# A fused metaformer block on one core: the order of three DVE operations and one wait

### What does this kernel compute?

```python
# conv part, run on the image and on its transpose, the two results summed
t  = ln(x_tokens, ln0)                      # after a plain layernorm over channels
y1 = ln(t, ln1)
t  = t + (sigmoid(y1) * y1) @ W_out.T       # silu
y2 = ln(t, ln2)
wht = y2 @ W_whiten.T
k  = square(relu(wht @ W_key.T))            # 128 -> 512
t  = t + sigmoid(wht @ W_recep.T) * (k @ W_value.T)
x  = x + out1 + out2                        # x1 in the kernel
# expert part: the experts choose tokens
logits = ln(x_tokens) @ gate_w.T + gate_b   # 64 experts
vals, idx = top_k(softmax over tokens, 8)   # per expert and image
x[idx] += expert_ffn(sum_k vals * ln(x)[idx]) * vals
```

### What was edited?

On DVE, the scaling of the third layernorm (`scale_rows(2, ...)`, L608) goes ahead of x1's sum (L629). The silu product (L617) stood behind the wait for the logits; it now stands ahead of that wait and waits for the tanh alone. The statistics of the first layernorm are split: the first half stays ahead of the silu product, the second half comes behind it and behind the logits' wait, ahead of the maximum. The signal for these statistics comes with the second half.

```diff
--- before.py
+++ after.py
@@ -600,7 +600,8 @@
                         source_ready(k + 1)
                     for g in range(h * GROUPS // 2, (h + 1) * GROUPS // 2, 2):
                         last = nc.vector.bn_stats(st[n][:, g:g + 2, :].rearrange("p a s -> p (a s)"), pair(src, g))
-                last.then_inc(stats_ready[n], 1)
+                if 1 in halves:
+                    last.then_inc(stats_ready[n], 1)
 
             def scale_rows(n, dst, src, u):
 
@@ -621,6 +622,10 @@
                 if real(f) and not real(e):
 
                     silu(f)
+                if real(e):
+
+                    wait(dve, z2_turned, at(e, -1))
+                    scale_rows(2, z2, t1[:, :, :], e)
                 if real(b):
 
                     wait(dve, rk_turned, b)
@@ -628,10 +633,6 @@
                     for h in range(2):
                         tt(flat(half(x1[:, b[0] % 2, :, :], h)), flat(half(res[:, b[0] % 2, :, :], h)),
                            ms[:, h * HALF:(h + 1) * HALF], ALU.add).then_inc(x1_ready, 1)
-                if real(e):
-
-                    wait(dve, z2_turned, at(e, -1))
-                    scale_rows(2, z2, t1[:, :, :], e)
                 if real(b):
                     stats(3, x1[:, b[0] % 2, :, :], lambda k: wait(dve, x1_ready, b, 2, k))
                 if real(e):
@@ -650,15 +651,17 @@
                     scale_rows(3, z3, x1[:, b[0] % 2, :, :], b)
                 if real(d):
                     wait_dma(dve, x_loaded[d[0] % 4], d, 4)
-                    stats(0, xt[:, d[0] % 4, :, :])
+                    stats(0, xt[:, d[0] % 4, :, :], halves=(0,))
+                if real(f) and real(e):
+                    silu(f)
                 if real(c):
 
 
                     wait(dve, cand_kept, at(c, -2), 2)
                     wait(dve, exp_ready, at(c, -2))
                     wait(dve, lg_ready, c)
-                if real(f) and real(e):
-                    silu(f)
+                if real(d):
+                    stats(0, xt[:, d[0] % 4, :, :], halves=(1,))
                 if real(c):
 
                     nc.vector.max(mx[:, c[0] % 2, :], lg[:, :]).then_inc(max_ready, 1)
```

### What did one profiled run look like?

The page is one execution under the profiler, slowest core; times in us unless marked ns, Lnnn a source line. Parts: engine busy times, 40 slices in busy tenths (PEclk is TensorE's granted clock), DMA queues, the critical chain, the costliest instruction groups (busy, mean ns, idle before and its releaser), DMA issues.

```text
span 1594.7 us, 23850 instructions
## 1 busy us (share of the span) xinstructions
PE 1421.9 (89%) x7064; PEld 935.5 (59%) x7064; DVE 1369.0 (86%) x2610; ACT 1212.7 (76%) x1715; POOL 1171.4 (73%) x1012
## 2 busy tenths in 40 slices
PE   3899999999999999999999999999999999996592
PEld 2666666666666666666666665666666666663262
DVE  4789999999999999999999999999999999886651
ACT  3688888888888888888888888888888888875120
POOL 5788877788787887778877787778877778734203
PEclk9999999999999999999999999999999999998697
DMA  2231111111111111111111111111111111004680
GB/s 79 91 148 53 41 53 53 39 53 39 53 53 39 53 39 53 53 39 53 40 54 53 39 53 39 53 53 39 53 40 53 49 43 53 28 27 164 222 353 27
DMA packets 24251, 104.36 MB, mean 65 GB/s; under 512 B 3088, under 2 KB 3088, under 8 KB 19984
## 3 DMA queue, kind: packets, MB, share of 16 engines
q1 hardware_dynamic: 23184, 101.72, 17.0%
q0 software_dynamic: 1024, 2.10, 0.5%
HBM read 69.21 MB, written 34.60 MB: 65 GB/s over the span
## 4 chain that ended last, share of the span: by engine, by line
DVE 47%; PE 36%; issue 8%; ACT 4%; POOL 2%; DMA 1%; DVEq 1%; SPq 0%; POOLq 0%; ACTq 0%
DVE work L617 12%; PE kv L888 11%; DVE work L608 9%; PE misc L863 9%; DVE work L689 7%; PE key L873 6%; DVE t_tok L679 5%; PE misc L932 4%; DVE stats L602 4%; DVE x_tok L629 4%; ACT logits L508 3%; DVE unit_index L683 3%; DVE unit_max L664 2%; PE key L1015 1%; PE misc L951 1%
## 5 line engine op out<-in xcount | busy, mean ns | idle before, releaser
L888 PE MATMUL kv<-hidden,constants 128*128 128x512 f32 x1024 | 498.2, 599 | 1.2 <-ACT hidden L455 1.2
L336 POOL TENSOR_TENSOR rstd<-var,minus_half 128x8 f32<-128x8 f32 x256 | 423.6, 1655 | 15.0
L332 POOL TENSOR_TENSOR var<-stats,eps_of_sums 128x8 f32<-128x8 f32 x256 | 163.0, 637 | 251.9 <-DVE stats L602 247.3
L450 ACT ACTIVATE hidden<-key,bias_key_recep 128x1024 f32<-128x1024 f32 x256 | 283.8, 1109 | 66.4 <-PE key L873 64.9
L455 ACT ACTIVATE hidden<-hidden 128x1024 f32<-128x1024 f32 x256 | 271.0, 1058 | 8.1
L863 PEld LDWEIGHTS misc<-ident,work 128*128 128x128 f32 x1536 | 175.6, 141 | 162.9 <-DVE work L608 93.4
L888 PEld LDWEIGHTS kv<-hidden,constants 128*128 128x128 f32 x1024 | 175.7, 189 | 160.4 <-issue 113.5
L863 PE MATMUL misc<-ident,work 128*128 128x128 f32 x1536 | 204.4, 276 | 67.9 <-DVE work L608 66.3
L617 DVE SCALAR_TENSOR_TENSOR work<-work 128x1024 f32<-128x1024 f32 x64 | 196.5, 3070 | 68.4 <-ACT logits L508 63.1
L873 PE MATMUL key<-y_chan_hi,w_key_recep_hi 128*128 128x512 f32 x512 | 218.6, 427 | 0.0
L459 ACT ACTIVATE z_tok<-t_tok,shift,rstd 128x128 f32<-128x128 f32 x512 | 209.1, 479 | 10.5 <-POOL shift L339 10.5
(11 more groups left out here) (162 smaller groups left out, 2062.1 us busy)
## 6 DMA issues: line engine op xcount, KB each, us to landing
x_tok<-x_dram SPq DMA_DIRECT2D x64, 512.0 KB, 3.3
out_dram<-x_tok SPq DMA_DIRECT2D x64, 512.0 KB, 2.7
expert_weights<-wff_dram SPq DMA_DIRECT2D x16, 1024.0 KB, 9.2
work<-wff_dram SPq DMA_DIRECT2D x8, 1024.0 KB, 11.9
hidden<-wff_dram SPq DMA_DIRECT2D x4, 1024.0 KB, 8.8
x_tok<-wff_dram SPq DMA_DIRECT2D x4, 1024.0 KB, 9.8
constants<-cst_dram SPq DMA_DIRECT2D x1, 1026.5 KB, 6.1
x_tok<-out_dram,rows POOLq DMA_INDIRECT x16, 2.5
```

Source lines behind the costliest of these rows:

```text
L336: tt(out=rs, in0=var, in1=g_half[:, :], op=ALU.pow).then_inc(s, 1)
L450: nc.scalar.activation(hid[:, ch, :], kps[ch % 2][:, :], ACT.Relu, bias=bias_kr[:, ch:ch + 1]).then_inc(relu_done, 1)
L888: last = mm(kv[:, h * HALF:(h + 1) * HALF], col("w_value")[:, ch * P:(ch + 1) * P], hid[:, ch, h * HALF:(h + 1) * HALF], start=(ch == 0), ...
```

### How long did it take before?

| | |
|---|---|
| time, median of 3 runs (lowest to highest) | 1594.93 us (1594.66 to 1596.73) |
| the profiled execution's own time, its span | 1596.52 us, 1594.7 us |
| PE, busy | 1421.9 us (89%) |
| DVE, busy | 1369.0 us (86%) |
| ACT, busy | 1212.7 us (76%) |
| POOL (GpSimd), busy | 1171.4 us (73%) |
| chain that ended last | DVE 47%, PE 36%, issue 8%, ACT 4%, POOL 2% |
| granted TensorE clock, mean | 0.982 |

### Faster or slower?

The changed kernel takes 1493.47 us (median of 4 runs, 1492.34 to 1493.68); the kernel before, beside it, 1594.99 us.

A forecast was written before the change was run, and what follows sets the result against it. DVE and PE limit each other at about 22.1 us per unit; DVE stops being the limit. PE gets back 1.1 us over some 60 units, 66 us, giving 1529; predicted 1530 us, range 1510 to 1572.

The forecast's parts named there:

- the reading of the two long operations: On DVE, scaling (2.51 us) and silu product (3.17 us) wait for GpSimd's product to end, then work 1.1 to 1.2 us.
- who wins: On DVE, the moved scaling starts at 806.3 before GpSimd's 806.45; the silu product can start before GpSimd's 817.61.
- what PE gets back: PE's waits for scaling and silu product, about 0.9 and 0.3 us: 1.1 us over some 60 units, 66 us.
- two gains for two moves: PE waits 66.3 us for the scaling and 27.8 us for the silu product, 94.1 us together; each move addresses one.
- The way to the other side: Slower if GpSimd gets in first both times: 0.7 us of statistics on DVE over 60 units, 1637 us; chance 0.09.

### Why the prediction had the direction right and the size wrong

**What the change did.** The main cause of the 101.5 us is that DVE's third-layernorm scaling no longer stands still behind GpSimd's 128x1024 multiplication. With that scaling alone moved ahead of x1's sum the kernel took 1494.30 us against 1595.93; with the full changed order, but DVE made to wait until the multiplication had begun, 1595.78 us, ratio 0.9997. So the new place in the list gains nothing unless the scaling also starts ahead of GpSimd. An unblocked scaling in its old place was not run, and neither was the signal without the collision; by the rows the signal's delay of about 0.6 us would have left PE unhindered. The granted clock is no part of it: 1.00 in the steady stretch before and after.

**Right: the reading of the two long operations.** The forecast read 2.51 us for the scaling and 3.17 for the silu product as standing still until GpSimd's product ended, plus 1.1 to 1.2 us of work. After the change they take 1.21 and 1.23 us, and made to collide the scaling takes 3.28. The page "SBUF — State Buffer" of the Trainium skill, section "Who interferes with whom", says the same: a DVE instruction with two SBUF inputs contends with a GpSimd instruction that reads SBUF, for a lock that one of them holds alone, and the order of issue decides which one blocks. The trace agrees: L357 started 0.24 us behind the scaling and took 3.22 us instead of 2.38.

**Right: who wins.** The forecast let the scaling start at the end of DVE's last subtraction, 0.15 us ahead of GpSimd's multiplication (806.3 against 806.45). The lead was 0.24 us in the unit read, and the mean scaling in the steady loop is 1215 ns over 54 units. It also had DVE stop being the limit: PE is now busy for 1098 of the 1100 us between 200 and 1300.

**Wrong: what PE gets back.** The step that failed took 0.9 us of PE idle ahead of the transposes and 0.3 ahead of the attention's products, called it 1.1 us per unit (the two make 1.2) and multiplied by 60, which gave 66 us. It was 1.8 us per unit: 22.18 before, 20.38 after. PE's waits in the kernel before from 200 to 1300 us (total us, times, longest us), and the busy time of the engines in that stretch, before and then after (window, its us, busy us and instructions of PE, PEld, DVE, ACT and POOL, granted clock, DMA share, GB/s):

```profile
PE misc L863 <- DVE work L608: 48.1, 50, 1.4
PE misc L951 <- DVE work L617: 18.2, 50, 0.5
...
200.00:1300.00 1100.00, 1032.25 (x4866) 679.82 (x4866) 1015.62 (x1889) 922.36 (x1292) 883.12 (x743) 1.00 0.13 48
...
200.00:1300.00 1100.00, 1098.43 (x5292) 744.93 (x5292) 946.06 (x2045) 987.13 (x1404) 923.31 (x809) 1.00 0.14 51
```

The stretch holds 49.6 units before and 54.0 after. The two waits were 1.34 us per unit, not 1.1: besides the addition, the unit that was read waits less than the mean one. PE's busy time fell from 20.82 to 20.35 us per unit, 0.47 us that the forecast put at nothing. Together they make the 1.8 us. Where the 0.47 comes from can be read from PE's rows. PE's rows of the kernel before, around the two waits:

```profile
807.20 1.88 PE L888 MATMUL kv<-hidden,constants 128*128 128x512 f32 x4
809.96 1.09 PE L863 MATMUL misc<-ident,work 128*128 128x128 f32 x8 [0.89 <-DVE work L608]
810.81 0.47 PE L873 MATMUL key<-y_chan_hi,w_key_recep_hi 128*128 128x512 f32 x1
...
819.28 0.39 PE L873 MATMUL key<-y_chan_hi,w_key_recep_hi 128*128 128x512 f32 x1
...
821.14 2.05 PE L951 MATMUL misc<-constants,work 128*128 128x128 f32 x16 [0.34 <-DVE work L617]
822.95 0.48 PE L873 MATMUL key<-y_chan_hi,w_key_recep_hi 128*128 128x512 f32 x1
```

The same rows of the changed kernel:

```profile
783.94 0.39 PE L876 MATMUL key<-y_chan_hi,w_key_recep_hi 128*128 128x512 f32 x1
...
785.30 1.95 PE L954 MATMUL misc<-constants,work 128*128 128x128 f32 x16
787.00 0.48 PE L876 MATMUL key<-y_chan_hi,w_key_recep_hi 128*128 128x512 f32 x1
...
793.32 1.88 PE L891 MATMUL kv<-hidden,constants 128*128 128x512 f32 x4
795.03 1.04 PE L866 MATMUL misc<-ident,work 128*128 128x128 f32 x8
795.82 0.48 PE L876 MATMUL key<-y_chan_hi,w_key_recep_hi 128*128 128x512 f32 x1
```

Read from start to start. From the value product to the transposes: 2.76 us before, 1.71 after, so 1.05 us lost where the row shows 0.89 idle. From the key product to the attention's products: 1.86 against 1.36, so 0.50 us where the row shows 0.34. The attention's products themselves: 1.81 against 1.70. The transposes: 0.85 against 0.79. Together 1.72 us in this unit, of which the idle column shows 1.23.

The idle column shows less because rows of PE that follow each other unhindered overlap: the value product's 1.88 us are followed after 1.71. A stall eats that overlap first and shows as idle only beyond it. Over the whole span, PE's two waits fell from 94.1 to 16.8 us, 77.3 us, and its busy time from 1421.9 to 1394.5, 27.4 us, with the same 7064 matmuls: together 104.7, against 103.0 us of span. The forecast took 66 us for the first and nothing for the second. With the first at its measured 77.3 us alone the time would still have been about 1518 us: the overlap is what takes it below the range. The page "Perfetto Trace Analysis" of the Trainium skill, section "Identifying the Most-Contended Engine", calls matmul busy time no good measure of how close PE is to its limit, since matmuls are pipelined. The trace agrees: 27 us of busy time vanished here without any work vanishing.

**Wrong: two gains for two moves.** The forecast gave each move its own share of PE's waits. The silu product's move is worth nothing beside the other: with the scaling alone moved, 1494.30 us, and the silu product was short all the same (mean 1231 ns), since GpSimd's residual sum then came later against PE's gate products (2.11 us after their start, where it was 1.69), and the silu product, still behind the logits, started 0.09 us ahead of it. With the silu product alone moved, 1534.93 us: PE's wait for the scaling fell from 66.3 to 41.9 us although the scaling was still blocked. DVE's lateness was one quantity, fed by both collisions; either move cuts it, and with the scaling moved PE's own stream of 20.38 us per unit is the floor.

**The way to the other side did not come about.** The forecast put 1637 us on GpSimd getting in first both times. Neither happened. Made to happen for the scaling alone, with the silu product free, it costs the gain: 1595.78 us.
